# Two narrow attentions moved to one packed, token-major routine, with GpSimd's constants awaited later in the wide and top-k stages, the last unit's sums shared, and a gated layer's chunks reordered

### What is the reference?

```python
# layer 0 attention (l0a): gated linear attention, 16 heads of 64, run in chunks of 64 tokens
# layer 1 attention (l1a), causal, 16 heads of 8
q, k, v = silu(x @ Wq.T), silu(x @ Wk.T), silu(x @ Wv.T)
scores = (q_dir @ k_dir.T) * (r_q * q_scale) * (r_k * k_scale)      # per head
out = softmax(where(tril, scores, -inf)) @ v ; return out @ Wo.T
# layer 2 attention (l2a), no mask, 16 heads of 8
q, k = rope(x @ W_q.T), rope(x @ W_k.T)
out = softmax(q @ k.T / sqrt(8)) @ (x @ W_v.T) ; return out @ W_o.T
# cross attentions over the 6404 context tokens: l1x (8 heads of 64), l2x (16 heads of 64)
# layer 3 attention (l3a): low-rank scores, 1024 keys, run as 2 heads of 64
# layer 3 cross attention (l3s): 4 heads of 32, top 32 of the 6404 scores of each query, softmax over these
```

### What does the change do?

- `l1a` and `l2a` call a new routine, `token_attention`, instead of `attention`. It works in 8 units of four heads and 512 queries. The four heads lie in four row groups of TensorE for the scores and in four column groups for the values. It is written out without hardware loops. Query and key rows are placed by DMA. In the causal case, columns wholly above the diagonal are left out. The sums are inverted once per unit and spread by a matmul. The output weights are laid out for it in advance.
- In `wide_attention`, the wait for GpSimd's constants moves from the start of TensorE's, VectorE's and the DMA queue's programs to the first use. In the last unit of the long ones, VectorE also sums the odd tiles of the second half.
- In the top-k stage `l3s`, the constants are awaited after the projections of queries, keys and values, the one memset that the values need comes first, and the minimum over the mask is taken at the start.
- In `l0a`, the query and key projections of the next chunk are issued ahead of the state's transposes, the value projection behind them, VectorE adds the output ahead of the two other states, and the third state is updated within the next chunk. The filler matmuls (`keep`) are five and two and two in the next chunk's start, and those of three and four at the chunk's end are gone.

```diff
...
     by_vector = lambda i: 0 < i < nkt - 1 and i % (2 * RUN if nkt > 8 else RUN) == 0
     first_vec = min(i for i in range(nkt) if by_vector(i))
-    n_vec = sum(by_vector(i) for i in range(nkt))
-    n_pool = nkt - n_vec
-    vec_before = lambda k: (k // nkt) * n_vec + sum(by_vector(i) for i in range(k % nkt))
-    pool_before = lambda k: k - vec_before(k)
+    vector_tile = [by_vector(k % nkt) or (k // nkt == U - 1 and nkt > 8 and nkt // 2 < k % nkt < nkt - 1 and k % 2 == 1)
+                   for k in range(n_exp)]
+    vec_count = [0]
+    for mine in vector_tile:
+        vec_count.append(vec_count[-1] + mine)
+    vec_before = lambda k: vec_count[k]
+    pool_before = lambda k: k - vec_count[k]
     last_rows = SC - (nkt - 1) * P if nk > SC else P
...
-                eng.wait_ge(const, 1)
...
-                    if by_vector(i):
+                    if vector_tile[k]:
...
+                    if u == 0:
+                        eng.wait_ge(const, 1)
                     if hf == 0:
...
-                eng.wait_ge(const, 1)
...
+                    if h == 0:
+                        eng.wait_ge(const, 1)
...
+def token_attention(env, tag, scale, tok, w_out, causal):
...
+    nc, d, G, RK, A = env.nc, 8, 4, 24, 4
+    e = d + 1
+    CW = 2 * BANK
+    U = 2 * A
+    RB, NP_ = 3, 16
+    LAG, O_STEP, T_STEP, B_STEP, Y_STEP, LEAD = 4, 8, 10, 12, 15, 16
+    tiles, start = [], []
+    for u in range(U):
+        hf = u % 2
+        start.append(len(tiles))
+        for kt in range(4 * (hf + 1) if causal else NT):
+            for g in range(G):
+                tiles.append((u, kt, g, max(0, kt - 4 * hf) * P if causal else 0))
+    start.append(len(tiles))
+    n_exp = len(tiles)
...
+    def turns(u):
+        out = []
+        for qt in range(4 * (u % 2), 4 * (u % 2) + 4):
+            last = (qt + 1) * P if causal else S
+            out += [(qt, g, o, min(BANK, last - o)) for g in (0, 2) for o in range(0, last, BANK)]
+        return out
...
+    def due(k):
+        p = k + LEAD
+        for u in range(U - 1):
+            if p < start[u + 1]:
+                return ends[u + 1] + (ends[u + 2] - ends[u + 1]) * (p - start[u]) // (start[u + 1] - start[u])
+        return n_stream
...
+                def gather(a, into):
+                    for g in range(G):
+                        rows = slice((4 * a + g) * d, (4 * a + g + 1) * d)
+                        for r, (q, k) in enumerate(((qh, kh), (ql, kh), (qh, kl))):
+                            at = 32 * g + r * d
+                            if 'q' in into:
+                                eng.dma_start(qa[at:at + d, a, :], q[rows, :]).then_inc(gathered[a], 16)
+                            if 'k' in into:
+                                eng.dma_start(ka[at:at + d, a, :], k[rows, :]).then_inc(gathered[a], 16)
+                eng.wait_ge(a_free, 2)
+                gather(0, 'k')
+                for u in range(U):
+                    a, hf = divmod(u, 2)
+                    eng.wait_ge(rows_ready, u + 1)
+                    for g in range(G):
+                        at = 32 * g + RK
+                        to = qa[at:at + 2, a, hf * BANK:(hf + 1) * BANK].rearrange("p (t c) -> p t c", c=P)
+                        eng.dma_start(to, m_rows[8 * g:8 * g + 8, u % 2, :]).then_inc(placed[u], 16)
+                    if hf == 0 and a + 1 < A:
+                        gather(a + 1, 'qk')
...
+                    nonlocal m
+                    instruction.then_inc(made, 1)
+                    m += 1
+                    eng.wait_ge(made, m)
+                make(eng.memset(ka[:, :, :], 1.0))
...
+                make(eng.memset(V[:, :, :, 0:1], 1.0))
+                make(eng.tensor_copy(V[:, :, :, 1:], tok["v"].rearrange("p t (h x) -> p t h x", x=d)))
+                make(eng.memset(pick[:, :], 0.0))
+                for g in range(G):
+                    make(eng.memset(pick[32 * g:32 * g + 1, g:g + 1], 1.0))
+                eng.sem_inc(const, 1)
...
+                def stream_rows(bank, n):
+                    for _ in range(n):
+                        eng.matmul(bank, kh[:, 0:P], kh[:, 0:BANK], start=True, stop=True)
...
+                def maxima():
+                    for u in range(U):
+                        a, hf = divmod(u, 2)
+                        if hf == 0:
+                            eng.wait_ge(gathered[a], 16 * 6 * G)
+                        for i, (qt, g0, o, x) in enumerate(turns(u)):
+                            slot = take()
+                            stream_rows(slot[:, 0:BANK], 3 if u == 0 else 1)
+                            masked = causal and o + x == (qt + 1) * P
+                            for b in range(2):
+                                r = slice(32 * (g0 + b), 32 * (g0 + b) + RK)
+                                mm = eng.matmul(slot[:, b * BANK:b * BANK + x], qa[r, a, qt * P:(qt + 1) * P],
+                                                ka[r, a, o:o + x], start=True, stop=not masked)
+                            if masked:
+                                for b in range(2):
+                                    at = b * BANK + x
+                                    mm = eng.matmul(slot[:, at - P:at], ident_bf[:, :], mask_q[:, :],
+                                                    start=False, stop=True)
+                            mm.then_inc(a_full, 1)
+                            yield
+                            if i == 0 and u > 0:
+                                minus_maxima(u - 1)
+                                yield
+                    minus_maxima(U - 1)
+                    yield
...
+                    def scores(k):
+                        u, kt, g, c = tiles[k]
+                        a, hf = divmod(u, 2)
+                        r = slice(32 * g, 32 * g + RK + 2)
+                        if k >= RB:
+                            eng.wait_ge(e_ready, k - RB + 1)
+                        if k == start[u]:
+                            stream_rows(ring_b[:, k % RB, :], 14 if u == 0 else 4)
+                            eng.wait_ge(placed[u], 16 * G)
+                        masked = causal and kt >= 4 * hf
+                        mm = eng.matmul(ring_b[:, k % RB, c:], ka[r, a, kt * P:(kt + 1) * P],
+                                        qa[r, a, hf * BANK + c:(hf + 1) * BANK], start=True, stop=not masked)
+                        if masked:
+                            mm = eng.matmul(ring_b[:, k % RB, c:c + P], ident_bf[:, :], mask_k[:, :], start=False, stop=True)
+                        mm.then_inc(s_full, 1)
...
+                    def values(k):
+                        u, kt = tiles[k][:2]
+                        if kt == 0:
+                            if u > 0:
+                                eng.wait_ge(o_ready, u)
+                            else:
+                                eng.wait_ge(cleared, 1)
+                        eng.wait_ge(e_ready, k + G)
+                        for j in range(k, k + G):
+                            _, _, g, c = tiles[j]
+                            eng.matmul(oacc[32 * g:32 * g + e, c:], V[:, kt, 4 * (u // 2) + g, :], PR[:, j % NP_, c:],
+                                       start=kt == 0, stop=j + G >= start[u + 1]).then_inc(p_free, 1)
+                    def turn_sums(u):
+                        eng.wait_ge(o_ready, u + 1)
+                        slot = take()
+                        for tt in range(4):
+                            mm = eng.matmul(slot[:, tt * G:(tt + 1) * G], OT[:, u % 2, tt * P:(tt + 1) * P], pick[:, :],
+                                            start=True, stop=True)
+                        mm.then_inc(a_full, 1)
...
+                    def spread(u):
...
+                        eng.wait_ge(rec_ready, u + 1)
+                        slot = take()
+                        for tt in range(4):
+                            mm = eng.matmul(slot[:, tt * P:(tt + 1) * P],
+                                            rec_wide[:, tt, :, :].rearrange("p g r -> p (g r)"), env.ident[:, :],
+                                            start=True, stop=True)
+                        mm.then_inc(a_full, 1)
+                    def output(u):
+                        eng.wait_ge(on_ready, u + 1)
+                        slot = take()
+                        for tt in range(4):
+                            mm = eng.matmul(slot[:, tt * P:(tt + 1) * P], ON[:, u % 2, tt * P:(tt + 1) * P], wo[:, u // 2, :],
+                                            start=True, stop=True)
+                        mm.then_inc(a_full, 1)
...
+                    for k in range(n_exp):
+                        u = tiles[k][0]
+                        i = k - start[u]
+                        scores(k)
+                        j = k - LAG - 3
+                        if j >= 0 and (j - start[tiles[j][0]]) % G == 0 and tiles[j][1] > 0:
+                            values(j)
+                        if i == LAG + 6:
```

(171 more changed lines are left out.)

174 lines of the change are left out of this document (172 added, 2 removed).

### Where does the old version spend its time?

How to read it: one execution, slowest core, us unless ns; L and a number is a source line. 1 busy time by engine, 2 the same in 40 slices (tenths; PEclk the granted TensorE clock), 3 DMA queues, 4 the chain that set the end, 5 groups by cost and what they waited for, 6 DMA issues and landing times. The chain is left out here.

```text
span 8984.4 us, 114843 instructions
## 1 busy us (share of the span) xinstructions
PE 7603.8 (85%) x39241; PEld 3316.8 (37%) x39241; DVE 5676.6 (63%) x9129; ACT 3545.5 (39%) x6078; POOL 3108.3 (35%) x2738
## 2 busy tenths in 40 slices
PE   7999899999678889999688799999999955677655
PEld 6777322222242234443322244334444321222344
DVE  3444688887445566665466566666666655988754
ACT  2222377777323334444233244444444421222311
POOL 1000000000000058888100388888888942000000
PEclk8878799999789999999899899999999976788856
DMA  1000000000000010110000110110110000000000
GB/s 31 1 1 1 15 8 8 8 8 4 30 1 0 2 50 14 40 39 1 16 0 0 26 39 28 40 39 14 40 39 28 12 10 3 1 1 0 1 2 11
DMA packets 59902, 137.14 MB, mean 15 GB/s; under 512 B 15339, under 2 KB 30195, under 8 KB 54804
## 3 DMA queue, kind: packets, MB, share of 16 engines
q1 hardware_dynamic: 59398, 130.72, 5.7%
HBM read 77.50 MB, written 33.95 MB: 12 GB/s over the span
## 5 line engine op out<-in xcount | busy, mean ns | idle before, releaser
L1041 POOL TENSOR_TENSOR l2x_acc<-l2x_acc,l2x_PR 128x512 f32<-128x512 f32 (+1 forms) x1440 | 1836.0, 1308 | 250.4 <-ACT l2x_PR L1276 245.8
L1276 ACT ACTIVATE l2x_PR<-l2x_ring_b 128x512 f32<-128x512 f32 x1632 | 910.6, 598 | 1028.7 <-PE l2x_ring_b L1148 1020.8
L1360 DVE TENSOR_REDUCE l2x_mx<-l2x_ring_a 128x1 f32<-128x1024 f32 x768 | 907.0, 1219 | 350.7 <-PE l2x_ring_a L1107 336.2
L1733 ACT ACTIVATE l0xs_PR<-l0xs_ring_b 128x512 f32<-128x512 f32 x1632 | 883.8, 601 | 431.7 <-PE l0xs_ring_b L1648 425.0
L1765 DVE TENSOR_REDUCE l0xs_mx<-l0xs_ring_a 128x1 f32<-128x1024 f32 x768 | 904.8, 1220 | 233.0 <-PE l0xs_ring_a L1619 227.1
L1041 POOL TENSOR_TENSOR l1x_acc<-l1x_acc,l1x_PR 128x512 f32<-128x512 f32 x720 | 917.1, 1307 | 122.9 <-ACT l1x_PR L1276 120.7
L1159 PE MATMUL l2x_oacc<-l2x_PR,l2x_V 128*64 128x512 f32 x3264 | 779.7, 603 | 0.0
L1276 ACT ACTIVATE l1x_PR<-l1x_ring_b 128x512 f32<-128x512 f32 x816 | 453.5, 598 | 539.3 <-PE l1x_ring_b L1148 535.1
L1148 PE MATMUL l2x_ring_b<-l2x_qb,l2x_kb_ones 66*128 66x512 f16 x1632 | 621.8, 381 | 0.0
L1147 PE MATMUL l2x_ring_b<-l2x_qa,l2x_ka 128*128 128x512 f16 x1632 | 620.8, 380 | 0.4 <-ACT l2x_PR L1276 0.4
L2015 POOL COPY l0f_w_s<-l0f_w_all 128x768 f32 x17 | 14.0, 822 | 1626.0 <-DMA l0f_w_all<-in_l0f_w 1383.8
(11 more groups left out here) (799 smaller groups left out, 13005.3 us busy)
## 6 DMA issues: line engine op xcount, KB each, us to landing
l2x_ka<-l2x_k_parts SPq DMA_DIRECT2D x28, 816.0 KB, 8.4
l2x_k_parts<-l2x_stage SPq DMA_DIRECT2D x84, 256.0 KB, 2.3
l2x_kb_ones<-l2x_k_parts SPq DMA_DIRECT2D x14, 816.0 KB, 13.3
l1x_ka<-l1x_k_parts SPq DMA_DIRECT2D x12, 816.0 KB, 8.2
l1x_k_parts<-l1x_stage SPq DMA_DIRECT2D x36, 256.0 KB, 2.3
l0f_w_all<-in_l0f_w SPq DMA_DIRECT2D x1, 6528.0 KB, 18.2
l1x_kb_ones<-l1x_k_parts SPq DMA_DIRECT2D x6, 816.0 KB, 13.1
l1x_ka<-l1x_stage SPq DMA_DIRECT2D x24, 128.0 KB
```

The lines of the kernel that those rows point to most:

```text
L1041: eng.tensor_tensor(to, to, pr, ALU.add).then_inc(summed, 1)
L1276: eng.activation(PR[:, k % NP_, :], ring_b[:, k % RB, :], ACT.Exp, scale=scale).then_inc(e_ready, 1)
L1360: eng.tensor_reduce(m[:, tt, c:c + 1], slot[:, :], AX.X, ALU.max).then_inc(a_free, 1)
L1733: eng.activation(PR[:, k % NP_, :], ring_b[:, k % RB, :], ACT.Exp, scale=scale).then_inc(e_ready, 1)
```

### How long did it take before?

| | |
|---|---|
| median of 3 runs | 8907.22 us (8895.48 to 8921.74) |
| the profiled execution | 8986.15 us, span 8984.4 us |
| mean granted TensorE clock | 0.9 of full speed |
| TensorE (PE) busy | 7603.8 us (85%) |
| VectorE (DVE) busy | 5676.6 us (63%) |
| ScalarE (ACT) busy | 3545.5 us (39%) |
| GpSimd (POOL) busy | 3108.3 us (35%) |

### What was predicted before the run?

Stages were taken as serial, with TensorE setting the pace in l1a and l2a. Savings of 540 (attentions), 70 (constants), 26 (shared sums) and 15 (l0a) sum to 651 us: 8907 becomes about 8255 us, range 8150 to 8350.

### Did it help?

Faster: a run takes 5.9% less time than it did.

The changed kernel takes 8390.83 us (median), the kernel before 8910.31 us in the same comparison: a ratio of 0.941, 95% interval 0.9378 to 0.9442. It is faster by about 520 us, where 652 us were forecast, and it lies above the range of 8150 to 8350. One of its four timed executions took 11742.93 us at a granted clock of 0.57 and counts in the median but not in the ratio; the other three took 8369.62 to 8405.07 us, with a median of 8376.6.

A forecast was written before the change was run, and what follows sets the result against it.

The forecast's parts named there:

- 540 us for the two attentions: l1a and l2a: packed like l0xs, tiles take 0.75 and 0.87 us, saving 270 us in each stage, 540 together.
- the start: l1a and l2a: first units' maxima and gathers by DMA delay the first exponential some 15 and 20 us.
- the 0.12 us a tile: l1a: columns above the diagonal go, so a tile takes 0.75 us against 0.87 us in l2a.
- forecast 15 us: l0a: projections move under VectorE's sums, but the sums come later; 1 us a chunk gained, 15 in all.
- The later wait for GpSimd's constants: l1x and l2x: the constants hold TensorE for 14.4 us at the start; about 30 us go in both.
- The shared sums: Last unit of l1x and l2x: GpSimd alone needs 34.48 us in l2x; shared, 13 us go in each.
- 40 us were forecast: l3s: GpSimd's constants hold TensorE for 52.2 us; about 40 us of that go.
- The rival of the forecast: l1a, l2a: DMA hops stall units and throttle the clock, 2.1 us a tile stays; l0a loses; about 8950 us, slower 0.02.

### Why was the prediction wrong?

**The outcome and its main cause.** The kernel became faster by 520 us, 8910.31 to 8390.83. The main cause is the new attention routine in l1a and l2a: with the old routine put back in these two stages alone the kernel takes 8753.65 us, so it is worth 363 us, with room for some 320 to 400. It wins because four value matmuls of 9 columns stand in four column groups: the 512 matmul records of l2a cost 83.5 us of TensorE instead of 257.3. With four heads side by side the exponentials of l2a run over 252 us instead of 519, those of l1a over 245 instead of 430. The Trainium skill says in TensorEngine Tiling (Array Packing), Key Properties, that tiles of the array work independently and in parallel; the trace agrees, with 0.16 us a record against 0.50.

**The step that failed: 540 us for the two attentions.** The forecast took the pace of l0xs, the cross attention that was packed already, over to l1a and l2a: 0.78 us for a tile of 128 keys by 512 queries, adjusted to 0.75 and 0.87 us, and with it the granted clock of 1.00 in the middle of l0xs. The clock did not come along. In the stretch from the first to the last exponential it is 0.69 in l1a and 0.82 in l2a, where it was 1.00 before the change. The tiles took 1.28 and 0.98 us. TensorE is busy for 97% and 92% of these stretches, so it sets the pace at whatever clock it gets. Busy time times granted clock gives its work at full clock, and splits the miss (237.37 and 230.78 us are the busy times):

| | l1a | l2a |
|---|---|---|
| forecast for the stretch | 144 us | 222 us |
| TensorE's work at full clock | 237.37 x 0.69 = 164 us | 230.78 x 0.82 = 189 us |
| with the idle time of the stretch | 172 us | 209 us |
| measured | 245 us | 252 us |
| put down to the clock | 73 us | 43 us |
| put down to the work | 28 us | -13 us |

So some 116 us of the 154 us that the two stages fall short in the traces (386 of 540) are put down to the clock. The split is an estimate. It assumes that the idle time would stay and that busy time times clock measures the work. The second is good to some 20 us: with the filler matmuls (which only keep TensorE busy) left out in these stages it falls by 30 and 49 us where by their count 19 and 30 us went, and with more of them it rises by 37 and 40 us where 32 and 45 us came. What shows that the clock costs time is the pace inside l2a, 0.88 us a tile at full clock and 1.33 us where the mean was 0.64, with the same work a tile (0.82 and 0.80 us). The 28 us in l1a are work that 0.75 us a tile left out. The mask matmuls of 128 columns are likely the most of it, as their two groups are busy for 33 and 22 us at the low clock; no run takes them out alone.

The rest of the miss, some 24 us, is the start, a term that was named and sized too small: the first exponential comes 28 us later than before in l1a and 31 us in l2a (forecast 15 and 20). The placing by 24 small DMAs, issued in two queues some 0.75 us apart, is the smaller part; the first maxima matmul comes only 3 and 7 us later. From there to the first exponential it is 35.8 us instead of 10.2 in l1a and 37.9 instead of 13.9 in l2a, since the maxima of four heads, and all or half of the next unit's, now come before it, where it was those of one head.

**Whether the clock is a cause or only a companion.** It follows what TensorE is given. Without filler matmuls the two stretches had 0.61 and 0.56, with one in each turn of the maxima 0.69 and 0.82, with three 0.88 and 0.93. With three, l1a's stretch held 32 us more of work and was 10 us shorter, so the clock gave back some 42 us there. And without l1a's mask, so with 256 full tiles for 192 partly clipped ones, its clock rose from 0.69 to 0.85, and 33% more tiles took the same 245 us (one execution). So leaving out the tiles and columns above the diagonal, which needs mask matmuls, bought no time in this stretch, and the 0.12 us a tile that the forecast took off for it did not come. Nor does filler buy time here: with none, one and three the stretches took 229, 245 and 235 us in l1a and 274, 252 and 262 us in l2a, and the two stages as a whole 691, 690 and 687 us. The kernel's ratios to before, 0.9368, 0.941 and 0.9374, do not differ beyond their intervals. What the filler gives in clock it takes in work. Packing alone does not lower the clock either: l0xs, packed the same way, has 0.95 over its whole stage. The Trainium skill, in TensorE: Matmul & The Clock Gate (What's actually happening), says that the gate sets the clock by how busy TensorE has been recently. Here the clock fell to 1.2 GHz in l2a with TensorE busy for 13.33 of the 14 us ahead of it and stayed there for 16 us with TensorE busy throughout, so busy time as the profile shows it does not foretell it; the mix of matmuls must be looked at as well. Which property of them counts stays open.

**l0a: forecast 15 us, worth 53 us.** With the old l0a put back the kernel takes 8444.08 us, 53 us more, with room for some 5 to 90, so the times alone do not rule out 15. The traces do not leave it at that: the old l0a took 932 and 898 us, the new one 761 to 808 us in five executions, though a part of this is the clock of single executions. The step that was sized wrong: the forecast held that VectorE's sums, coming later, would eat up what the projections under them gain, all but 1 us a chunk. I read that cost from a chunk at 1.2 GHz. There VectorE waits 7.67 us for TensorE ahead of its sums, so sums placed ahead of the output look free and sums placed behind it look like a new cost. At full clock VectorE came last: the output's sum began 0.16 us after the two others had ended, and they stood in its way by 3 us. Moving the output forward and the next projections under the sums, and dropping the seven filler matmuls of the chunk's end, cut 6.4 us from the chain in each chunk, and the shortest chunk went from 48.75 to 43.02 us; what each of the three gives was not run. 16 x 5.7 = 91 us would be the gain at full clock throughout, at the upper edge of what was timed. Whether the timed gain is really smaller, and why, stays open.

**The small terms.** The later wait for GpSimd's constants and the shared sums were forecast at 14.4 and 13 us for each of l1x and l2x; the stages became shorter by 17.3 and 16.7 us. The start gave 8.8 and 8.6 us, as a wait of 6.4 and 6.0 us for the weights' DMA came out from behind the 14.4 us for the constants. The shared sums gave 8.1 and 8.0 us, as ScalarE's exponentials set the pace once GpSimd no longer did. In l3s and what follows it, 40 us were forecast and 45.9 us came, as the projections now run while GpSimd writes, and start 45 us earlier: this step held.

**The other side.** The rival of the forecast, that the routine throttles TensorE's clock, named the right mechanism. But it put the DMA hops between units as its cause and the old pace of 2.1 us a tile as its size; 1.28 and 0.98 us were measured, and none of it entered the sum or the range.

### What carries over to other kernels?

A pace borrowed from a similar stage holds only with that stage's granted clock: when a change alters the mix of matmuls, as by packing narrow ones together or clipping their columns, forecast once at full clock and once at a lower one, and let the range hold both. Multiply TensorE's busy time by its granted clock before comparing work, as an estimate that was off by up to 20 us in 250 here, and read dependencies in a loop from an iteration at full clock, since a slow one hides which engine comes last. When a large wait is removed, look for the load that was hidden behind it. When heads are joined into units, count what must be done for a whole unit before its first tile.

### What did the runs show of the hardware that was not expected?

- The granted clock fell from 2.4 to 1.2 GHz after 14 us of which TensorE was busy for 13.33 us, and it stayed low for 16 us in l2a with TensorE busy throughout (from 4320 to 4336 us).
- Filler matmuls raise it steadily, 0.56, 0.82 and 0.93 in l2a and 0.61, 0.69 and 0.88 in l1a with none, one and three of them per maxima turn, while the two stages together took 691, 690 and 687 us.
- 192 tiles, half of them clipped, took 245 us with their mask matmuls at a clock of 0.69, and 256 full tiles of the same routine in the same place took 245 us at 0.85.
- The same instructions of the new l0a took 808, 761, 785, 784 and 785 us in five profiled executions, with clocks of 0.90, 0.97, 0.93, 0.93 and 0.93. Two of its chunks fell to 1.2 GHz in the first (62.9 us instead of 43.0), none in the second and one in each of the others.
